# A pre-norm graph layer on one core: the skip bias moved from a matmul to an adding transfer of POOL's queue

### What does this kernel compute?

```python
h = relu(layernorm(x))                       # (50000, 256)
q = h @ Wq + bq;  k = h @ Wk + bk;  v = h @ Wv + bv
e = edge_attr @ We
alpha = sum(q[dst] * (k[src] + e), per head) / sqrt(32)
ex = exp(alpha - segment_max(alpha, dst)[dst])
alpha = ex / segment_sum(ex, dst)[dst]
out = segment_sum((v[src] + e) * alpha, dst)
out = out + h @ Ws + bs
return x + out
```

### What does the change do?

The bias row of `bs` leaves the matmuls. It is loaded once onto all partitions, four times side by side (`bs_all`, 4 KB a partition), and in each step POOL's queue adds it to the finished x rows by one adding transfer between two SBUF tiles. POOL does that for step n - 1 at the head of its step n, before the gathers, and waits for both `y_add` of step n - 1. SyncE stores the rows of step n - 1 in step n, after that transfer and after the load of step n + 3. To make room, the table of all breaks (`breaks`) goes: VectorE computes the breaks of one group at a time, in place of a ScalarE copy. The late tables move a step back, VectorE's first `low_of_hT` comes before the second tile's statistics, and POOL's wait for all scatters moves behind the issue of the last transfer.

```diff
-        bias2 = sb("bias2", [P, 3 * D], F32R)
+        bias2 = sb("bias2", [P, 2 * D], F32R)
+        bs_all = sb("bs_all", [P, JT, D])
...
             def store_y(n):
                 u = n % 2
+                sp.wait_ge(s_y_bs[u], 16 * (n // 2 + 1))
...
                     load_x(n + AHEAD)
-                for pair in range(2):
-                    sp.wait_ge(s_y[pair], n + 1)
-                store_y(n)
+                if n >= 1:
+                    store_y(n - 1)
 
             for n in range(TILES):
                 step(n)
+            store_y(TILES - 1)
...
+            def add_skip_bias(n):
+                p, tiles = nodes(n == FULL)
+                for pair in range(2):
+                    pool.wait_ge(s_y[pair], n + 1)
+                rows = x_in[n % XR][0:p, 0:tiles, :]
+                pool.dma_start(rows, bs_all[0:p, 0:tiles, :], accum_op=ALU.add).then_inc(s_y_bs[n % 2], 16)
+
             def step(n):
+                if n == 1:
+                    pool.wait_ge(s_bs, 16 * JT)
+                if n >= 1:
+                    add_skip_bias(n - 1)
                 if n + AHEAD < TILES:
                     gather(n + AHEAD)
...
+            add_skip_bias(TILES - 1)
             for m in range(weighed_in(TILES - 2)[-1] + 1, SCATTERED):
...
-            pool.wait_ge(s_scattered, 16 * TILES)
             pool.wait_ge(s_fix, 2)
             pool.wait_ge(s_fixed, 1)
             pool.indirect_dma_start(
                 out=out[:, :], out_offset=bass.IndirectOffsetOnAxis(ap=fix_rows[:, 0:1], axis=0),
                 in_=fixed, in_offset=None, bounds_check=N - 1, oob_is_err=False, compute_op=ALU.add).then_inc(s_fix_out, 16)
+            pool.wait_ge(s_scattered, 16 * TILES)
             pool.wait_ge(s_fix_out, 16)
...
-                act.wait_ge(s_break, 1)
-                act.activation(brk[:, :], breaks[:, b, :], ACT.Copy).then_inc(s_brk, 1)
...
-            def breaks_of_groups():
-                dve.wait_ge(s_by_group, 16 * GT)
-                dve.wait_ge(s_const, 5)
-                dve.tensor_tensor(breaks[:, :, 1:P], by_group[:, :, 0:P - 1], by_group[:, :, 1:P],
-                                  ALU.subtract).then_inc(s_break, 1)
+            def breaks_of_group(b):
+
+                if b == 0:
+                    dve.wait_ge(s_by_group, 16 * GT)
+                    dve.wait_ge(s_const, 5)
+                dve.tensor_tensor(brk[:, 1:P], by_group[:, b, 0:P - 1], by_group[:, b, 1:P],
+                                  ALU.subtract).then_inc(s_brk, 1)
...
             edge_statistics(0)
             node_statistics(0)
             shifts(0)
+            low_of_hT(0)
             edge_statistics(1)
             node_statistics(1)
-            low_of_hT(0)
...
                     for c in range(KC):
-                        pe.matmul(at, hT_low[pair][:, k, c, 0:p], w_qs[0][:, c, D:2 * D],
-                                  start=False, stop=False)
-                    done = pe.matmul(at, ones2[:, 0:p], bias2[:, 2 * D:3 * D], start=False, stop=True)
+                        done = pe.matmul(at, hT_low[pair][:, k, c, 0:p], w_qs[0][:, c, D:2 * D],
+                                         start=False, stop=c == KC - 1)
                 done.then_inc(s_mm[pair], 1)
```

More of the change, by code:

```diff
@@ L176, in build @@
         alpha = [sb(f"alpha{g}", [P, GH]) for g in range(2)]
-        breaks = sb("breaks", [GH, GROUPS, P + 1], BF16)
         brk = sb("brk", [GH, P + 1])
@@ L236, in build @@
         SPLITS = ((w_qs, given_qs), (w_kv, given_kv), (w_e, given_e))
-        bias_row = v_ring[0:1, 0:3, :].rearrange("p j d -> p (j d)")
+        bias_row = v_ring[0:1, 0:2, :].rearrange("p j d -> p (j d)")
         bias_high = bias2[0:1, :]
-        bias_low = v_ring[0:1, 3:6, :].rearrange("p a d -> p (a d)").bitcast(F32R)
+        bias_low = v_ring[0:1, 3:5, :].rearrange("p a d -> p (a d)").bitcast(F32R)
         bias_k_all = qk[:, :]
@@ L317, in build @@
         s_y = sem2("y_pair_ready")
+        s_bs = sem("skip_bias_loaded")
+        s_y_bs = sem2("y_with_skip_bias")
         s_k = sem("k_ready")
@@ L323, in build @@
         s_by_group = sem("dst_by_group_loaded")
-        s_break = sem("breaks_ready")
         s_spans = sem("spans_ready")
@@ L505, in _ @@
             pool.memset(minus_half[:, :], -0.5).then_inc(s_const, 1)
-            pool.memset(breaks[:, :, :], 0.0).then_inc(s_const, 1)
+            pool.memset(brk[:, :], 0.0).then_inc(s_const, 1)
             pool.memset(end_breaks[:, :], 0.0).then_inc(s_const, 1)
@@ L610, in _ @@
                               given[at + FIRST + P:E].rearrange("(t p) -> t p", t=1)).then_inc(s_raw, 16)
-            for k, given in enumerate((bq, bk, bs)):
+            for k, given in enumerate((bq, bk)):
                 act.dma_start(bias_row[:, k * D:(k + 1) * D], given.rearrange("(a b) -> a b", a=1))\
@@ L619, in _ @@
             act.dma_start(bias_k_all, bk[:].partition_broadcast(P)).then_inc(s_bias_all, 16)
+            for j in range(JT):
+                act.dma_start(bs_all[:, j, :], bs[:].partition_broadcast(P)).then_inc(s_bs, 16)
             def turned_scores(b):
@@ L786, in late_tables @@
             def late_tables(n):
-                if n == 0:
+                if n == 1:
                     keys_of_tiles()
-                if n == 1:
-                    breaks_of_groups()
-                if n == 2:
+                if n == 3:
                     scatter_tables()
-                if n == 3:
+                if n == 4:
                     end_tables()
@@ L1000, in step @@
                 late_tables(n)
+                if n % GT == 4:
+                    breaks_of_group(n // GT)
                 if b >= 0 and n % GT == 0:
@@ L1015, in step @@
                     add_sums(m, weighed_in(n)[-1])
-            dve.wait_ge(s_bias_in, 48)
+            dve.wait_ge(s_bias_in, 32)
             dve.tensor_copy(bias_high, bias_row[:, :]).then_inc(s_bias_cut, 1)
@@ L1139, in attr_transposes @@
                     wait(pe, s_att, n // GT)
-                if n == 3:
+                if n == 4:
                     pe.wait_ge(s_same_next, 5)
-                if n == 4:
+                if n == 5:
                     pe.wait_ge(s_end_keys_read, 1)
```

### What does the profiler show before the change?

How to read it: one execution, slowest core, us unless ns; L and a number is a source line. 1 busy time by engine, 2 the same in 40 slices (tenths; PEclk the granted TensorE clock), 3 DMA queues, 4 the chain that set the end, 5 groups by cost and what they waited for, 6 DMA issues and landing times.

```text
span 886.6 us, 17675 instructions
## 1 busy us (share of the span) xinstructions
PE 843.5 (95%) x6415; PEld 797.7 (90%) x6415; DVE 792.4 (89%) x1839; ACT 542.5 (61%) x1166; POOL 603.1 (68%) x508
## 2 busy tenths in 40 slices
PE   1899999999999999999999999999999999999992
PEld 0789999999999999999999999999999999999981
DVE  4698889989999899899999998998999989989972
ACT  1556766666666666666666666666666666666610
POOL 5645547777777677676777777777767777777554
PEclk9999999999999999999999999999999999999997
DMA  6345555565666666666667667676677666666553
GB/s 205 119 154 196 194 163 182 171 208 186 182 200 191 184 193 184 206 191 184 204 198 185 191 191 207 188 198 199 193 188 193 203 188 193 212 187 191 137 96 46
DMA packets 74323, 161.34 MB, mean 182 GB/s; under 512 B 14057, under 2 KB 39772, under 8 KB 74236
## 3 DMA queue, kind: packets, MB, share of 16 engines
q1 hardware_dynamic: 44186, 109.74, 38.1%
q0 software_dynamic: 28352, 48.89, 24.0%
q10 hardware_dynamic: 1698, 1.58, 0.6%
HBM read 98.29 MB, written 64.30 MB: 183 GB/s over the span
## 4 chain that ended last, share of the span: by engine, by line
PE 88%; DVE 4%; DMA 2%; issue 2%; POOL 2%; ACT 1%; ACTq 0%; POOLq 0%; DVEq 0%
PE ps_y L1167 20%; PE ps_y L1172 10%; PE ps_kv L1182 10%; PE ps_hT L1155 10%; PE ps_y L1174 5%; PE ps_kv L1204 5%; PE ps_kv L1187 5%; PE ps_q L1182 5%; PE ps_hT_edge L1127 5%; PE ps_sums L1213 4%; PE ps_q L1187 3%; PE ps_kv L1207 2%; PE ps_e L1145 2%; DMA e_in<-in_edge_attr,tile_rows 2%; PE ps_q L1192 1%
## 5 line engine op out<-in xcount | busy, mean ns | idle before, releaser
L522 POOL DMA_INDIRECT x_edge<-in_x,tile_rows x196 | 206.5, 1054 | 178.7 <-PE ps_e L1145 125.5
L651 ACT ACTIVATE normed<-x_in,shift,rstd 128x256 f32<-128x256 f32 x391 | 221.6, 592 | 0.0
L1167 PE MATMUL ps_y<-w_qs_high,hT_high 128*128 128x256 f32 (+1 forms) x782 | 218.5, 302 | 0.0
L1167 PE MATMUL ps_y<-w_qs_low,hT_high 128*128 128x256 f32 (+1 forms) x782 | 202.4, 281 | 0.0
L536 POOL DMA_INDIRECT out_rows<-final,tile_rows x98 | 160.3, 1636 | 34.3 <-issue 20.7
L872 DVE TENSOR_TENSOR hT_low<-ps_hT,hT_high 128x512 fp32r<-128x512 f32 x196 | 133.7, 682 | 31.9 <-ACT hT_high L671 30.6
L1172 PE MATMUL ps_y<-w_qs_high,hT_low 128*128 128x256 f32 (+1 forms) x782 | 155.4, 280 | 0.0
L514 POOL TENSOR_TENSOR rstd<-var_eps,minus_half 128x6 f32<-128x6 f32 x98 | 132.9, 1357 | 29.5 <-DVE var_eps L894 24.5
L1167 PEld LDWEIGHTS ps_y<-w_qs_high,hT_high 128*128 128x128 f32 (+1 forms) x782 | 147.7, 189 | 0.0
L1167 PEld LDWEIGHTS ps_y<-w_qs_low,hT_high 128*128 128x128 f32 (+1 forms) x782 | 147.7, 189 | 0.0
L909 DVE TENSOR_TENSOR x_in<-ps_y,x_in 128x512 f32<-128x512 f32 x196 | 133.2, 679 | 15.4 <-PE ps_y L1174 15.1
(11 more groups left out here) (161 smaller groups left out, 1790.2 us busy)
## 6 DMA issues: line engine op xcount, KB each, us to landing
x_in<-in_x SPq DMA_DIRECT2D x97, 512.0 KB, 6.0
out_rows<-x_in SPq DMA_DIRECT2D x97, 512.0 KB, 3.1
dst_row<-dst_table SPq DMA_DIRECT2D x98, 64.0 KB, 5.0
x_edge<-in_x,tile_rows POOLq DMA_INDIRECT x196, 5.4
e_in<-in_edge_attr,tile_rows POOLq DMA_INDIRECT x98, 4.8
out_rows<-final,tile_rows POOLq DMA_INDIRECT x98
final<-dst_table SPq DMA_DIRECT2D x7, 56.0 KB
x_in<-in_x SPq DMA_DIRECT2D x1, 336.0 KB, 5.9
```

Of the source, the lines that this page charges most:

```text
L522: pool.indirect_dma_start(out=to, out_offset=None, in_=table[:, :], in_offset=bass.IndirectOffsetOnAxis(ap=tile_rows[:, n, k:k + 1], axis= ...
L651: done = act.activation(normed[0:p, j, :], x_in[n % XR][0:p, j, :], ACT.Relu, scale=rstd[r][0:p, 2 + j:3 + j], bias=shift[r][0:p, 2 + j:3 ...
L1167: pe.matmul(at, hT[pair][:, k, c, 0:p], w_qs[part][:, c, D:2 * D], start=c == 0 and part == 0, stop=False)
```

### How long did it take before?

| what | before |
|---|---|
| median of 3 runs | 889.0 us (888.22 to 889.07) |
| the profiled execution | 888.36 us, span 886.6 us |
| busy over the span | PE 95%, DVE 89%, POOL 68%, ACT 61% |
| busy from 400 to 600 us, of 200 us | PE 199.75, DVE 188.21, POOL 145.21, ACT 131.20 |
| PE's granted clock, 400 to 600 us | 1.00 |
| DMA engines' busy share, 400 to 600 us | 0.69 |
| chain that ended last | PE 88%, DVE 4%, DMA 2%, POOL 2% |

### What was expected?

POOL was to bound the step at 8.6 us, above the 7.93 to 8.0 us floor: 0.2 us more than before, 20 us over 95 steps. With the ends cancelling, 889 + 20 gave about 909 us, range 855 to 955.

### Did it help?

New time over old: 1.0172, so slower.

The changed kernel takes 904.4 us (median of 4 runs, 900.1 to 908.2) against 889.0 us before, a ratio of 1.0172 with a 95% interval of 1.0136 to 1.0208: slower by 1.7%. The profiled execution has a span of 906.1 us against 886.6. The runs of the changed kernel lie 0.9% apart, those of before 0.1%; its slowest run, 908.2 us, is the profiled one.

A forecast was written before the change was run, and what follows sets the result against it.

The forecast's parts named there:

- the matmuls' gain: On TensorE: each skip-bias matmul delays the next by 0.12 us, so dropping 391 saves about 45 us, 0.46 us a step.
- POOL's price: On POOL's queue: the adding transfer's gap and descriptor writing exceed its spare time of about 1.0 us, making the step 8.6 us.
- the new floor: Per step: TensorE falls from 8.39 to 7.93 us and VectorE needs 7.9 us, so no step under 7.93 to 8.0 us.
- its gap: On POOL: the gap of 0.3 us that stands before every transfer, which the adding transfer needs too.
- POOL's other work: On POOL, apart from the adding transfer: its own work takes about 7.4 us a step.
- The strongest way to the other side: On POOL: descriptors of 0.4 us or less mean at most 8.1 us a step and about 860 us; faster had chance 0.39.
- 17 to 24% of the span more: On the DMA engines: 49 MB more, on top of a share of 0.69; may add waits, nothing put in the sum.
- the chain adding transfer, store, load: Before the statistics read new rows: store 3.1 us, load 6.0 us, with about two steps and 3 us available; might add waits.
- The rearranged ends: At the ends of the kernel: the rearrangement saves about 2 us.
- the later last store: At the end of the kernel: costs as much as the rearranged ends save, about 2 us.

### Why the prediction named the right side and size, by a sum whose errors cancelled

The forecast was 909 us, slower, in a range of 855 to 955; 904.4 us was measured. The main cause that it named, POOL fills up and stops the step before TensorE's gain can show, is there, but alone it does not make the kernel slower. With the adding transfer cut to 16 floats of a partition, so the same instructions and packets on POOL but hardly any bytes, the kernel took 880.7 us, faster than before. The full bytes take it from 880.7 to 904.4 us. So **the outcome is settled by the bytes of the adding transfer: 23.7 us, and with them VectorE's waits for gathered rows go from 6.6 to 56.3 us.**

The whole difference, by medians of runs in which one part was changed at a time:

| step | time | difference |
|---|---|---|
| before | 889.0 us | |
| matmul kept, no adding transfer, all else changed | 896.05 us | +7.1 |
| matmul gone as well | 873.1 us | -23.0 |
| adding transfer of 16 floats: POOL's time, and the store that waits for it | 880.7 us | +7.6 |
| adding transfer in full: the bytes | 904.4 us | +23.7 |

The forecast had 0, about -45, about +65 and 0 in these four places. That it came within 5 us of the time is luck: it had the matmuls' gain and POOL's price too large, and the bytes at nothing.

The four runs of the changed kernel had a mean granted clock of 0.987, 0.994, 0.991 and 0.988 and took 908.2, 900.1, 901.3 and 907.5 us; those with the short transfer had 0.994 to 0.996. At 0.994 the bytes still cost 900.1 - 880.7 = 19.4 us, so the clock does not explain them.

The steps of the prediction, point by point:

- **"Dropping 391 matmuls takes 45 us off TensorE, and 7.93 to 8.0 us a step is the new floor."** The kernel gained 23.0 us by it, and the mean step without matmul and transfer was 8.23 us. TensorE did shrink, but VectorE was then busy 189.16 of 200 us and waited 28.6 us for gathers. A floor from an engine's busy time (7.9 us) left out the waits between engines this near each other, and those for gathers.
- **"The adding transfer costs POOL its gap and 0.9 to 1.0 us, so a step takes 8.6 us."** The back-to-back step of POOL is 8.28 us. Two terms were mis-sized. The transfer's record has a mean of 1.14 us, but it begins directly behind the scatter or overlaps its end (by up to 0.5 us), so that it adds only 0.99 us to the step (median of 58 steps without a wait), where gap and descriptors were put at 1.2 to 1.3 us. POOL's other work was put at 7.4 us and takes 7.3 us (7.2 us in the steps of the kernel before that had no wait): what was left after the waits for TensorE still held 24.5 us of waits for VectorE ahead of `rstd`, 0.25 us a step. With the transfer's bytes cut away, POOL's part came to 7.6 us over the kernel without it, where the forecast had some 65 us from its floor to 8.6 us a step. This is the step that failed, and by it alone the side would have been wrong: with the short transfer the kernel was 8 us faster than before. The 7.6 us is itself a net figure, as VectorE's waits for gathers fell by 22.0 us there and those for POOL's `rstd` rose by 44.0 us. The strongest way to the other side was named as descriptors of at most 0.4 us; they cost more than that, and the kernel with the short transfer was still faster.
- **"The DMA engines get 17 to 24% of the span more; that may add waits, but nothing in the sum."** The other error that set the outcome. Adding cost 249 us of all 16 engines for 50.4 MB, 27% of the span; the share rose from 0.67 to 0.93 between the runs with short and full transfer. VectorE's waits for gathers went up by 49.7 us between these two and those for POOL's `rstd` down by 33.1 us (47.0 to 13.9); the time went up by 23.7 us.
- **Which transfer is late.** The forecast looked at the chain adding transfer, store, load. In the changed kernel VectorE waited 0.7 us for x rows in all, so this chain was not what cost. It is near its limit, though: with the adding transfer issued behind POOL's gathers and `rstd`, the kernel took 997.5 us and VectorE waited 105 us for x rows. What was late were the gathers. With the short transfer VectorE comes for the gathered rows 3.31 us behind the end of the last descriptors and never waits in 80 steps; with the full one it waits in 45 of them, for landings of 3.60 to 6.08 us. Before the change VectorE came 5.39 us behind, and one may think that POOL's lost time took that room and the bytes then stretched the landing past it. This is argued and not shown: the kernel with neither transfer nor matmul has the room and few bytes (share 0.72), and gathers landed late in 27 of 80 steps, after 4.02 to 7.00 us. There the store is issued 0.46 us behind the load, with the short transfer 5.1 us behind it, so when the other transfers run may count as much as how many bytes they move. The bytes alone, with POOL as free as before, have no clean measurement: the kernel that made plain copies in front of each store took 1046.9 us, led by the serial waits for copies and stores.
- **"The rearranged ends save about 2 us and the later last store costs as much."** The tail was 2.0 us shorter in the kernel with the matmul kept, but that kernel was 7.1 us slower in all. Its start was 5.9 us later: VectorE's first statistics waited 6.5 us for the first gather (1.4 us before), and four broadcast loads of the bias are issued from 9.9 us on, ahead of it. That these four loads delay the gather is read from the order in the trace and was not tested. The steps took 4.1 us more; there the stores now stand directly behind the loads, and waits for gathers rose from 7.4 to 19.6 us (5.1 us of it at the start), which was not taken apart further.

The Trainium skill, "DMA: Bandwidth & Descriptors", section "Anatomy of one DMA — SWDGE (gpsimd) path", calls descriptor generation "small, variable". Here it was not small for the issuing engine: the records on POOL have a mean of 1.14 us for 512 KB and of 1.36 us for 8 KB, with the same number of packets. The same page, section "SWDGE vs HWDGE vs iDMA", says that an accumulating transfer can be issued from GpSimd only; so the instruction couldn't go to an idler queue, and no run here tried it.

Whether the gathers are late because all 16 engines are full, because they stand behind 512 KB in POOL's queue, or because of when the other transfers run is open. With the bytes on SyncE's queue, gathers were late too (17 waits in 80 steps against none), so their own queue isn't needed for it; but that kernel, at 967.7 us, was led by late x rows, and the order of its stores had changed as well.

### What carries over to other kernels?

Before work is moved to a DMA queue, price three things: the issuing engine's time laid end to end for one step, the engines' share by the rate of that kind of transfer (here a MB of adding took 1.5 to 2 times what a MB of plain copies did), and how long each prefetch has between its issue and its first use. What removing work from the leading engine is worth is bounded by the distance to the second one and can be far less: here 23 of 45 us came.

### What did the runs show of the hardware?

- An adding transfer between two SBUF tiles took 4.9 us of all 16 engines for a MB; plain copies took 2.5 us in one kernel and 3.2 us in another.
- Its cost on POOL does not hang on the bytes: POOL's step without a wait was 8.28 us with 512 KB and 8.30 us with 8 KB (medians), with 42448 packets in the queue both times.
- Moving the adding transfer on POOL behind three gathers and `rstd`, 5.1 us of work, changed the time by 93 us (904.4 to 997.5 us), at a buffer ring that add, store and load pass in turn; the mean granted clock fell as well, to 0.957 in the profile.
